# Final layer norm of an attention and mixture-of-experts layer: eight chunks, normalised on ScalarE

### What does this kernel compute?

```
def _layernorm(x, axis=-1, eps=1e-05):
    m = jnp.mean(x, axis=axis, keepdims=True)
    v = jnp.var(x, axis=axis, keepdims=True)
    return (x - m) / jnp.sqrt(v + eps)

x = L0_attn_x
x = _layernorm(x + attention(x))
x = _layernorm(x + experts(x))      # this norm
return x
```

### Which lines change?

The final norm goes by eight chunks of four tiles: eight loads and eight stores of 512 KB. VectorE makes the statistics, the reciprocal of the root and a shift, -mean x reciprocal, by one small operation for each chunk. ScalarE takes the root and also normalises every tile, as scale x tile + shift with one scale and one shift for each row (`ACT.Identity`). GpSimd has no part in the final norm. The buffer of statistics keeps its eight places. ScalarE does the root of chunk i ahead of the normalisation of chunk i - 1.

```diff
+NF = 8
+FT = NT // NF
...
-            q = NT // 4
-            for i in range(4):
-                sp.dma_start(x1[:, i * q:(i + 1) * q, :], acc[0:B * S].rearrange("(q n p) d -> q p n d", q=4, p=P)[i]).then_inc(s_acc[i], 16)
-            for i in range(4):
-                sp.wait_ge(s_fin, (q - q // POOL_SHARE) * (i + 1))
-                sp.wait_ge(s_finp, q // POOL_SHARE * (i + 1))
-                sp.dma_start(out.rearrange("(q n p) d -> q p n d", q=4, p=P)[i], x1[:, i * q:(i + 1) * q, :]).then_inc(s_out, 16)
-            sp.wait_ge(s_out, 16 * 4)
+            def block_of(t, i):
+                return t.rearrange("(q n p) d -> q p n d", q=NF, p=P)[i]
+
+            for i in range(NF):
+                sp.dma_start(x1[:, i * FT:(i + 1) * FT, :], block_of(acc[0:B * S], i)).then_inc(s_acc[i], 16)
+            for i in range(NF):
+                sp.wait_ge(s_fin, FT * (i + 1))
+                sp.dma_start(block_of(out, i), x1[:, i * FT:(i + 1) * FT, :]).then_inc(s_out, 16)
+            sp.wait_ge(s_out, 16 * NF)
...
-            for n in range(0, NT, POOL_SHARE):
-                pool.wait_ge(s_recip2, n // (NT // 4) + 1)
-                nc.gpsimd.tensor_scalar(x1[:, n, :], x1[:, n, :], mv2[:, n, 0:1], rstd2[:, n:n + 1], ALU.subtract, ALU.mult).then_inc(s_finp, 1)
...
-            q = NT // 4
-            for i in range(4):
+            def root(i):
                 act.wait_ge(s_cstep, i + 1)
-                nc.scalar.activation(rstd2[:, i * q:(i + 1) * q], rstd2[:, i * q:(i + 1) * q], ACT.Sqrt).then_inc(s_sqrt2, 1)
+                nc.scalar.activation(rstd2[:, i * FT:(i + 1) * FT], rstd2[:, i * FT:(i + 1) * FT], ACT.Sqrt).then_inc(s_sqrt2, 1)
+
+            def finish(i):
+
+                act.wait_ge(s_shift2, i + 1)
+                for n in range(i * FT, (i + 1) * FT):
+                    nc.scalar.activation(x1[:, n, :], x1[:, n, :], ACT.Identity, bias=shift2[:, n:n + 1],
+                                         scale=rstd2[:, n:n + 1]).then_inc(s_fin, 1)
+
+            for i in range(NF):
+                root(i)
+                if i:
+                    finish(i - 1)
+            finish(NF - 1)
...
-            def finish(i):
-                part = slice(i * q, (i + 1) * q)
+            def shifts(i):
+                part = slice(i * FT, (i + 1) * FT)
                 dve.wait_ge(s_sqrt2, i + 1)
                 nc.vector.reciprocal(rstd2[:, part], rstd2[:, part]).then_inc(s_recip2, 1)
                 dve.wait_ge(s_recip2, i + 1)
-                for n in range(i * q, (i + 1) * q):
-                    if n % POOL_SHARE:
-                        nc.vector.tensor_scalar(x1[:, n, :], x1[:, n, :], mv2[:, n, 0:1], rstd2[:, n:n + 1], ALU.subtract, ALU.mult).then_inc(s_fin, 1)
+                nc.vector.scalar_tensor_tensor(out=shift2[:, part], in0=mv2[:, part, 0], scalar=-1.0, in1=rstd2[:, part],
+                                               op0=ALU.mult, op1=ALU.mult).then_inc(s_shift2, 1)
...
-            for i in range(4):
+            for i in range(NF):
                 dve.wait_ge(s_acc[i], 16)
-                if i:
-
-                    dve.wait_ge(s_aggr2, q * i)
-                for n in range(i * q, (i + 1) * q):
-                    nc.vector.bn_stats(stat2[:, n % q], x1[:, n, :]).then_inc(s_stat2, 1)
-                    if n > i * q:
+                for n in range(i * FT, (i + 1) * FT):
+                    if n >= NF:
+
+                        dve.wait_ge(s_aggr2, n - NF + 1)
+                    nc.vector.bn_stats(stat2[:, n % NF], x1[:, n, :]).then_inc(s_stat2, 1)
+                    if n > i * FT:
                         gather2(n - 1)
-                gather2((i + 1) * q - 1)
+                gather2((i + 1) * FT - 1)
                 roots(i)
                 if i:
-                    finish(i - 1)
-            finish(3)
+                    shifts(i - 1)
+            shifts(NF - 1)
```

More of the change, by code:

```diff
@@ L142, in program @@
     mv2 = sb("mv2", [P, NT, 2])
-    rstd2 = sb("rstd2", [P, NT])
-    stat2 = sb("stat2", [P, NT // 4, 6])
+    rstd2, shift2 = sb("rstd2", [P, NT]), sb("shift2", [P, NT])
+    stat2 = sb("stat2", [P, NF, 6])
     w_raw = v_flat[:, 0:2 * WN].rearrange("p (s n) -> p s n", s=2)
@@ L220, in program @@
     s_ldbu, s_ldbd = ([sem(f"{s}_{w}_bias_loaded") for s in ("even", "odd")] for w in ("up", "down"))
-    s_seed, s_acc, s_cstep, s_recip2 = sem("acc_seeded"), [sem(f"acc_loaded_{i}") for i in range(4)], sem("final_step"), sem("final_inverted")
-    s_stat2, s_finp = sem("final_stats"), sem("final_by_pool")
+    s_seed, s_acc, s_cstep, s_recip2 = sem("acc_seeded"), [sem(f"acc_loaded_{i}") for i in range(NF)], sem("final_step"), sem("final_inverted")
+    s_stat2, s_shift2 = sem("final_stats"), sem("final_shifts")
     s_aggr2, s_sqrt2, s_fin, s_out = sem("final_moments"), sem("final_roots"), sem("final"), sem("out_written")
@@ L320, in piece_at @@
         return attn[:, m, S * b + QH * qh:S * b + QH * (qh + 1)]
-    POOL_SHARE = 8
     CONSTS = 10
@@ L1367, in _ @@
             result(NTILE // 2, 0)
-            q = NT // 4
             def roots(i):
-                part = slice(i * q, (i + 1) * q)
-                dve.wait_ge(s_aggr2, q * (i + 1))
+                part = slice(i * FT, (i + 1) * FT)
+                dve.wait_ge(s_aggr2, FT * (i + 1))
                 nc.vector.tensor_scalar(rstd2[:, part], mv2[:, part, 1], EPS, None, ALU.add).then_inc(s_cstep, 1)
-            def finish(i):
-                part = slice(i * q, (i + 1) * q)
+            def shifts(i):
+                part = slice(i * FT, (i + 1) * FT)
                 dve.wait_ge(s_sqrt2, i + 1)
@@ L1380, in finish @@
                 dve.wait_ge(s_recip2, i + 1)
-                for n in range(i * q, (i + 1) * q):
-                    if n % POOL_SHARE:
-                        nc.vector.tensor_scalar(x1[:, n, :], x1[:, n, :], mv2[:, n, 0:1], rstd2[:, n:n + 1], ALU.subtract, ALU.mult).then_inc(s_fin, 1)
+                nc.vector.scalar_tensor_tensor(out=shift2[:, part], in0=mv2[:, part, 0], scalar=-1.0, in1=rstd2[:, part],
+                                               op0=ALU.mult, op1=ALU.mult).then_inc(s_shift2, 1)
             def gather2(n):
                 dve.wait_ge(s_stat2, n + 1)
-                nc.vector.bn_aggr(mv2[:, n], stat2[:, n % q]).then_inc(s_aggr2, 1)
-            for i in range(4):
+                nc.vector.bn_aggr(mv2[:, n], stat2[:, n % NF]).then_inc(s_aggr2, 1)
+            for i in range(NF):
                 dve.wait_ge(s_acc[i], 16)
-                if i:
-                    dve.wait_ge(s_aggr2, q * i)
-                for n in range(i * q, (i + 1) * q):
-                    nc.vector.bn_stats(stat2[:, n % q], x1[:, n, :]).then_inc(s_stat2, 1)
-                    if n > i * q:
+                for n in range(i * FT, (i + 1) * FT):
[3 more added lines that the diff above has]
+                    if n > i * FT:
                         gather2(n - 1)
-                gather2((i + 1) * q - 1)
+                gather2((i + 1) * FT - 1)
                 roots(i)
                 if i:
-                    finish(i - 1)
-            finish(3)
+                    shifts(i - 1)
+            shifts(NF - 1)
 def kernel(L0_attn_x, L0_attn_wq, L0_attn_bq, L0_attn_wk, L0_attn_bk, L0_attn_wv, L0_attn_bv, L0_attn_wo, L0_attn_bo,
```

### Where does the old version spend its time?

How to read it: one execution, slowest core, us unless ns; L and a number is a source line. 1 busy time by engine, 2 the same in 40 slices (tenths; PEclk the granted TensorE clock), 3 DMA queues, 4 the chain that set the end, 5 groups by cost and what they waited for, 6 DMA issues and landing times.

```text
span 2359.6 us, 51629 instructions
## 1 busy us (share of the span) xinstructions
PE 2197.7 (93%) x18812; PEld 1320.6 (56%) x18812; DVE 2048.0 (87%) x3115; ACT 1766.9 (75%) x3403; POOL 450.2 (19%) x316
## 2 busy tenths in 40 slices
PE   7999999999999999999999998618999999999992
PEld 3433333333333333333333335518999999999992
DVE  4679999999999999999999944737888888898885
ACT  2248888888888888888888884216888888888881
POOL 7540000000000010100100001771222222222222
PEclk9979999999999999999999998658999999999996
DMA  7340333143414361432343001343545444545325
GB/s 238 112 117 7 68 90 85 49 116 71 106 43 107 78 178 51 105 70 86 83 104 57 5 15 44 140 159 104 158 125 154 128 122 127 162 124 159 63 51 158
DMA packets 161262, 237.05 MB, mean 100 GB/s; under 512 B 26256, under 2 KB 134288, under 8 KB 152080
## 3 DMA queue, kind: packets, MB, share of 16 engines
q1 hardware_dynamic: 138736, 205.63, 31.0%
q0 software_dynamic: 21600, 28.46, 6.3%
q10 hardware_dynamic: 768, 0.79, 0.2%
HBM read 193.68 MB, written 110.34 MB: 129 GB/s over the span
## 4 chain that ended last, share of the span: by engine, by line
PE 84%; POOL 5%; DVE 4%; issue 3%; ACT 2%; DMA 1%; ACTq 0%; POOLq 0%; SPq 0%; DVEq 0%
PE ring L754 27%; PE pv_bank L770 24%; PE ring L899 14%; PE ring L880 7%; PE pv_bank L880 7%; POOL slots L659 3%; DVE mpart L1128 2%; PE ring L732 1%; PE ring L865 1%; ACT probs L1005 1%; ACT part L990 1%; PE ring L692 1%; PE ring L687 1%; DVE stat L1395 0%; DVE halves L1098 0%
## 5 line engine op out<-in xcount | busy, mean ns | idle before, releaser
L1128 DVE TENSOR_REDUCE mpart<-ring 128x2 f32<-128x1024 f32 x1024 | 1240.0, 1223 | 36.4 <-PE ring L732 32.0
L1005 ACT ACTIVATE probs<-ring 128x512 f32<-128x512 f32 x2048 | 1112.2, 595 | 160.4 <-PE ring L754 35.7
L754 PE MATMUL ring<-kq 50*128 50x512 f32 x2048 | 751.9, 446 | 0.3 <-ACT probs L1005 0.3
L732 PE MATMUL ring<-kq 48*128 48x512 f32 x2048 | 743.3, 447 | 6.6 <-DVE mpart L1128 6.4
L770 PE MATMUL pv_bank<-probs,v_all 128*32 128x256 f32 x8192 | 657.8, 393 | 6.1 <-ACT part L990 6.1
L754 PEld LDWEIGHTS ring<-kq 50*128 50x128 f32 x2048 | 308.6, 186 | 417.3 <-ACT probs L1005 399.2
L899 PE MATMUL ring<-x_r,w_r 128*128 128x256 f32 x2832 | 396.4, 287 | 5.8 <-DVE w_r L1286 4.3
L770 PEld LDWEIGHTS pv_bank<-probs,v_all 128*32 128x32 f32 x8192 | 162.0, 108 | 379.1 <-issue 197.6
L899 PEld LDWEIGHTS ring<-x_r,w_r 128*128 128x128 f32 x2832 | 364.3, 194 | 6.4 <-issue 4.5
L1049 ACT ACTIVATE arena<-ring,bup_sb 128x256 f32<-128x256 f32 x472 | 241.9, 513 | 130.2 <-PE ring L899 128.1
L732 PEld LDWEIGHTS ring<-kq 48*128 48x128 f32 x2048 | 303.2, 186 | 28.3 <-DVE mpart L1128 23.2
(11 more groups left out here) (140 smaller groups left out, 1289.6 us busy)
## 6 DMA issues: line engine op xcount, KB each, us to landing
v_all<-w_exp SPq DMA_DIRECT2D x118, 1024.0 KB
slots<-zeros SPq DMA_DIRECT2D x25, 2112.0 KB, 8.7
kq<-turned SPq DMA_DIRECT2D x180, 128.0 KB, 6.0
turned<-stage SPq DMA_DIRECT2D x32, 512.0 KB, 3.9
arena<-slots SPq DMA_DIRECT2D x59, 264.0 KB, 3.1
bdn_sb<-b_exp SPq DMA_DIRECT2D x59, 128.0 KB, 2.1
arena<-x_t SPq DMA_DIRECT2D x8, 512.0 KB, 5.3
attn<-part SPq DMA_DIRECT2D x128, 32.0 KB
```

What stands on the lines that cost most here:

```text
L732: last = nc.tensor.matmul(dst, kq[rows, p % 2, 0, q_at:q_at + P], kq[rows, p % 2, 1, k_at:k_at + QC], start=True, stop=True)
L754: nc.tensor.matmul(dst, kq[rows, p % 2, 1, kt * P:(kt + 1) * P], kq[rows, p % 2, 0, q_at:q_at + QC], start=True, stop=True).then_inc(s_afu ...
L1005: nc.scalar.activation(probs[:, g % 4, i, :], bank, ACT.Exp, scale=float(1.0 / np.sqrt(HD))).then_inc(s_aread, 1)
L1128: nc.vector.tensor_reduce(mpart[:, half % 2, h, t, 2 * kh:2 * kh + 2], ring[:, at_bank:at_bank + 2, :], X, ALU.max).then_inc(s_wread, 1)
```

### What were the times without the change?

| | |
|---|---|
| time, median of 3 runs | 2359.61 us (2358.83 to 2363.87) |
| profiled execution, its own time | 2361.42 us |
| its span | 2359.6 us |
| last addition to `acc` landed, loads issued | at 2323.65 us |
| first block landed, statistics begin | at 2329.68 us |
| loads of `acc`, issue to landing, min / median / max | 6.0 / 9.8 / 11.7 us |
| stores of the output, issue to landing, min / median / max | 4.4 / 4.5 / 4.8 us |
| busy share of the span: PE, DVE, ACT, POOL | 93%, 87%, 75%, 19% |

### What did the forecast say?

VectorE was taken to bound the final norm: first landing 2328.1, eight chunks of 2.2 us to 2345.7, ScalarE's last two chunks to 2348.8, last store to 2352.5 us; range 2349.5 to 2357.0 for 8 in 10.

### Faster or slower?

The edit hardly moved the run time (-0.39%).

The changed kernel takes 2351.45 us (median of 7 runs, 2345.37 to 2354.90). The kernel before, timed beside it, took 2358.68 us (median of 7, 2352.64 to 2363.87). The ratio is 0.9961 with a 95% interval of 0.9945 to 0.9977: faster, by 0.23% to 0.55%, or 5.4 to 13.0 us of 2358.68. That is clear of the scatter, but small: with a bar of 2% the two kernels take the same time.

The account below looks back on a forecast made before the run.

Parts of the forecast that it names:

- The limit before: Final norm before the change: VectorE is the limit from the first block's landing, busy 16.69 of 16.90 us.
- The halved load and store: Ends of the final norm: first chunk lands 1.55 us earlier, at about 2328.1; last store takes 3.65 instead of 5.2 us.
- VectorE's period: Middle of the final norm: statistics, epsilon, reciprocal and shift cost VectorE 2.2 us a chunk, 17.6 us for eight.
- ScalarE's term: Normalisation on ScalarE: 4 x 0.38 = 1.5 us a chunk, less than VectorE's period; last two chunks add 3.1 us.
- the tail of two chunks: End of the final norm: ScalarE normalises the last two chunks behind the last root, 3.1 us, to 2348.8.
- Longer activations: Risk on ScalarE in the final norm: they would bring the end to 2355 or so, within 0.2%.
- The sum: Whole final norm: its terms end at 2352.5 us, so about 7 us go, 0.3%.
- The chance of 0.82 for a faster kernel: Whole kernel: faster 0.82, same 0.14, slower 0.04.
- The DMA's floor: Final norm's loads and stores: 8.4 MB at 338 GB/s from about 2325 ends at 2350, then a store's tail.
- Table loads at each turn: ScalarE, Sqrt to Identity and back: 1.283 us each, about 4.3 us a chunk, end near 2368; chance 4%.

### Why was the prediction nearly right in its sum and wrong in one term?

What decided the outcome: the kernel got faster because the final norm, which nothing else overlaps, fell from 35.95 to 28.40 us in the traces, and that took both halves of the change together. Before, VectorE did the statistics and nearly all of the normalisation one after the other, 24.7 us between the first landing and the last store; now ScalarE normalises one chunk while VectorE is at the statistics of a later one, and the same part takes 21.1 us. Smaller loads and stores give the other 3.9 us. With eight chunks of four tiles but the normalisation left on VectorE and GpSimd the stage took 34.00 us; with the normalisation on ScalarE but four blocks of eight tiles it took 34.34 us. Alone the halves save 1.95 and 1.61 us, together 7.55, so 4.0 us exist only in the combination. By parts of the chain:

| us | first load | middle | last store | stage |
|---|---|---|---|---|
| before | 6.0 | 24.7 | 5.2 | 35.95 |
| eight chunks alone | 4.0 | 26.3 | 3.7 | 34.00 |
| ScalarE alone | 6.2 | 7.3 + 16.05 = 23.35 | 4.8 | 34.34 |
| both | 4.0 | 4.14 + 16.96 = 21.1 | 3.3 | 28.40 |

- The limit before. The prediction said that VectorE bounds the stage once the first block has landed. It did: it was busy for 16.69 of 16.90 us from 2337.5 us, about where the loads end, to the last store, and when smaller chunks alone left it all its work and doubled the number of its small operations, epsilon and reciprocal (2.7 us instead of 1.5), the middle grew to 26.3 us.
- The halved load and store. It sized the first landing, from a rate of 338 GB/s, at 1.55 us earlier and the last store at 3.65 us. Measured were 2.0 us earlier (4.0 instead of 6.0 us) and 3.3 us: 0.8 us better in all than said.
- VectorE's period. It said 2.2 us a chunk, 17.6 us for eight; measured were 2.15 us, and 17.0 us from the first landing to the start of the last eight tiles on ScalarE. That VectorE cannot go faster than this was shown by making ScalarE's operation cheaper in most chunks: VectorE's period stayed at 2.15 us and ScalarE began to wait for it. In the changed kernel itself VectorE is not the only limit, as was said, but tied with ScalarE (next point).
- ScalarE's term failed. The prediction took 0.38 us a tile from a copy out of PSUM without per-row operands, hence 1.5 us a chunk, with nothing for the chunk's root of 0.19 us and well below VectorE's period, and 3.1 us for the tail of two chunks. The new operation carries two operands, a scale and a shift for each row. It takes 588 ns, with 0.49 us from one start to the next, so a chunk takes 2.07 us and with its root the same 2.15 us as VectorE's, and the tail takes 4.04 us. A run in which the operands were left out chunk by chunk put the cause at 90 to 94 ns for each operand (404 ns without, 494 and 496 with one, 588 with both). This cost 0.9 us against the sum, at the end alone. In the middle it cost nothing, because VectorE happens to need 2.15 us a chunk as well; that is luck, since the prediction had counted on a margin of 0.7 us. A nearer row was on the page before, ScalarE's activation with one bias for each row, 513 ns at the same size:

```profile
L1049 ACT ACTIVATE arena<-ring,bup_sb 128x256 f32<-128x256 f32 x472 | 241.9, 513 | 130.2 <-PE ring L899 128.1
```

- Longer activations were named as a risk that would bring the end to 2355 or so. They came, at 588 ns instead of 384, but cost 0.9 us and not 2.5.
- The sum. It said 28.85 us for the stage (2323.65 to 2352.5) against 28.40 measured, a saving of 7.1 us against 7.55. The near hit is in part luck: ScalarE's tail was 0.9 us too short, while the first landing, VectorE's part and the last store were 0.45, 0.6 and 0.35 us too long, and these errors nearly cancel. The near hit of the whole time is luck too: the 2352.5 us are a place in the span of the kernel before, whose own time in that execution was 1.8 us longer (2361.42 against 2359.6); that the median of 2351.45 us lies 1.05 us away says little, as the seven runs range from 2345.37 to 2354.90. The ratio, 0.9961 (0.9945 to 0.9977), is 9.2 us with an interval of 5.4 to 13.0, which holds both 7.1 and 7.55.
- The chance of 0.82 for a faster kernel fits a bar as low as the 0.2% that the prediction itself spoke of. With a bar of 2% its own sum, 0.3%, meant the same time, and the 0.39% measured are the same time too.
- The DMA's floor. The prediction named as a bound the time that 8.4 MB of loads and stores need at 338 GB/s. It lay close and did not bind: the DMA moved 320 GB/s while ScalarE worked, after the first landing VectorE shows no wait for a load, and the last store took 3.3 us, where the eight stores took 2.9 to 5.8.
- Table loads at each turn between root (`Sqrt`) and normalisation (`Identity`) on ScalarE, the named way to a slower kernel: none occurred. There is one load of 1.283 us, ahead of the first root, as in the kernel before.

What stays open: each stage was traced once for each kernel, and the first load, which is alike in them, differs by up to 0.25 us (4.01, 3.99 and 3.76 us for 512 KB, 6.03 and 6.19 for 1 MB), so differences of a few tenths of a microsecond are not secured. The whole times do not confirm the split by themselves: with the normalisation on ScalarE alone they fell by 1.9 to 9.2 us, more than the 1.6 us that its stage shows, and why is not known. What GpSimd's absence is worth by itself was not run; in the trace of the kernel before it ended its last tile at 2353.27, 1.1 us ahead of VectorE's last, so it did not hold the last store up.

### What carries over to other kernels?

When work moves to a second engine, the stage becomes a pipeline, and its fill (here two blocks of statistics) and drain (two blocks of normalisation and a store) are paid in blocks: offloading and smaller blocks are worth trying together; here each half alone saved less than 2 of the 7.55 us. Take the cost of an operation from a row with the same operands: on ScalarE a scale and a shift for each row made a tile of 128x256 dearer by 184 ns than the plain copy (588 against 404 ns), while the copy in SBUF was only 20 ns dearer than the one out of PSUM (404 against 384). Where one short stage of a long kernel changes, measure from that stage's own start in the trace, since the time before it varied by more than the change was worth.

### What did the runs show of the hardware?

In this kernel's tiles of 128x256 a scale per row cost ScalarE as much as a shift per row, and the two added up: 404 ns without, 494 and 496 ns with one, 588 ns with both. The distance from one operation to the next grew by the same amount (four tiles took 1.33 us, then 1.70 and 2.07). The shift came with a change of function from `Copy` to `Identity`, and its cost includes what that change may cost. The first of eight loads of 512 KB landed 4.0 us after its issue where the first of four of 1 MB took 6.0, so half the data took more than half the time.
